# A graph layer and expert routing on one core: ScalarE makes the weighted one-hots of four more chunks

## The chip, the cores and the metric

The kernel runs on one core of a Trainium2 chip. The metric is the time of one execution on the device in microseconds (us), lower is better. Engines are named as in the profile: PE is TensorE (PEld its weight loads), DVE is VectorE, ACT is ScalarE, POOL is GpSimd, SP is the sync engine.

## The reference, cut to what matters

There are 3125 nodes with 256 features and 53125 weighted edges.

```
x = x + gnn(layernorm(x), src, dst, edge_weight, ...)
    # h = xn @ weight_l;  msgs = edge_weight * h[dst];  agg = segment_sum(msgs, src)
    # out = agg + bias_l + xn @ weight_r + bias_r
x = x + ffn(layernorm(x), ...)
    # top-1 of 8 experts, capacity 489 rows, relu MLP 256 -> 1024 -> 256, scaled by the probability
```

The change touches the segment sum alone: for each edge, a row of h is fetched, multiplied by the weight of the edge and added to its node.

## The kernel before

The nodes lie in 25 blocks of 128 (NB). The edges are cut into 6 chunks (SC = 6, numbered 0 to 5). Each chunk's edges are sorted by the block of their node, on the chip: DVE counts and ranks, builds one-hots of the ranks (L1167) and rows of records (L305), and PE multiplies them (L852) into a table. The table holds, for every block, a fixed number of tiles of 128 edges: POP = (2, 3, 3, 3, 3, 4) tiles for the six chunks, fewer for the last block (TAIL). Edges that don't fit are carried into the next chunk.

For a chunk s with a table, the blocks are summed one after the other, 25 blocks in 5 groups (g) of UN = 5 (u). For a block:

- ACT copies the indices of its tiles (`copy_idx`, L596). It waits until PE has summed the block five before it (`agg_done`), since indices, fetched rows and one-hots have room for five blocks.
- POOL issues one indirect DMA for each tile (L466), 128 rows of h of 1 KB each, once the indices are there.
- The weighted one-hot of each tile (128 edges x 128 nodes of the block: the edge's weight where the edge belongs to the node, else 0) is made in `hot`. In chunk 0 ACT makes it, in `first_hot` (L604 to L618) with three steps: absolute difference from the node number (L610), relu of one minus that (L614), and multiplication by the weight (L617). In chunks 1 to 5 DVE makes it, in one instruction a tile (`weighted_hot`, L1191). DVE's are made as soon as the block five before is added; ACT's right after the index copy.
- PE waits for the one-hots and for the fetched rows and multiplies them, one matmul a tile (`aggregate`, L872), then DVE adds the result to the nodes (L1201).

While a chunk is summed, the next one is sorted: in every one of its 25 slots, DVE and PE each do a share of the sort (`sort_step`), written out by hand: counting in the last five slots of the chunk before, ranking in slots 0 to 4, ten half pieces in chosen slots from slot 5 (HALF_SLOTS), and the table in slot 19 (slot 20 for chunk 1, whose sort starts five slots later). DVE's order in a slot is its share of the sort, the addition of the block, and then the one-hots of a block ahead. At the start of a chunk ACT makes the indices of blocks 0 and 1, then copies what is carried (`keep_carried`) and the next records (`next_records`), and then makes the indices of blocks 2 to 4. In this text blocks are numbered through all chunks: block 25 is the first of chunk 1, block 124 the last of chunk 4.

After chunk 5 come the second layer norm, the routing and the experts.

Of the kernel before, what the change touches and what calls it, by code (L numbers as in the profile page):

```python
# [26 lines left out]
P = 128  # L27
# [4 lines left out]
NB = -(-N_NODES // P)  # L32
# [5 lines left out]
SC = -(-EC // CC)  # L38
PAD = SC * CC - EC
EV = SC * CC  # L40
UN = 5
NG = NB // UN
# [5 lines left out]
POP = (2, 3, 3, 3, 3, 4)  # L48
# [3 lines left out]
TAB = tuple(NB * sum(POP[:s]) for s in range(SC + 1))  # L52
# [22 lines left out]
def graph_moe(nc, x, src, dst, edge_weight, weight_l, bias_l, weight_r, bias_r,  # L75
              gate_w, gate_b, w1, b1, w2, b2, h_rows, norm_rows, out):
    f32, f32r, bf16, f16 = mybir.dt.float32, mybir.dt.float32r, mybir.dt.bfloat16, mybir.dt.float16
    i32, u32 = mybir.dt.int32, mybir.dt.uint32
    ALU = mybir.AluOpType
    ACT = mybir.ActivationFunctionType  # L80
# [3 lines left out]
    def sb(name, shape, dt):  # L84
        return ctx.enter_context(nc.sbuf_tensor(name, shape, dt))
# [6 lines left out]
    def region(name, words):  # L92

        where[name] = -(-nc.sbuf_base // 32) * 32
        return sb(name, [P, words], mybir.dt.float32)
# [4 lines left out]
    def sem(name):  # L100
        return ctx.enter_context(nc.semaphore(name))

    with ctx:
# [24 lines left out]
        bias = sb("bias", [1, 2, D], f32)  # L128
# [29 lines left out]
        early = region("early", 2 * NB * D)  # L158
# [16 lines left out]
        odd = place("odd", parts["xnT"][1], 2 * D).bitcast(i32).rearrange("p (t d) -> p t d", t=2)  # L175
        over = place("over", parts["odd"][1], 4 * D).rearrange("p (i t d) -> p i t d", i=2, t=2)
        eps = sb("eps", [P, 1], f32)
        apart = sb("apart", [P, POP[0], P], f32)
        alike = sb("alike", [P, POP[0], P], f32)
        eps_root = sb("eps_root", [P, 1], f32)  # L180
        shift = sb("shift", [P, NB, 1], f32)
        stats = sb("stats", [P, UN, 6], f32)
# [76 lines left out]
        def used(banks, u):  # L259
# [7 lines left out]
            "total_ready base_ready var_ready std_ready ln_ready xn_ready tp_ready xt_ready hp_ready h_evac h_stored "  # L267

            "run_ready rec_ready calm row_ready xr_ready tail_ready rank_ready sort_used sort_done table_ready "
            "idx_ready hot_ready first_hot_ready agg_done acc_added "  # L270

            "x2_ready tp2_ready xt2_ready lg_ready lmax_ready exp_ready hote_ready pos_ready place_ready "
            "seat_done seats_ready from_ready row_from_ready x1_out "
# [6 lines left out]
        S = {n: sem(n) for n in names}  # L280
# [245 lines left out]
        def _(act):  # L526
# [66 lines left out]
            def copy_idx(Q, at, n, u, pop):  # L593

                act.wait_ge(Q["agg_done"], n * UN + (u + 1))
                act.activation(idx[:, u, 0:pop], t_dst[:, bass.ds(at + u * pop, pop)], ACT.Copy  # L596
                               ).then_inc(Q["idx_ready"], 1)

            def index_group(s, g, us=range(UN)):
                for u in us:  # L600
                    copy_idx(S, TAB[s] + g * (UN * POP[s]), g + s * NG, u, POP[s])
                    if u == s - 1:
                        act.activation(xr[:, u, :], xT[:, bass.ds(g * UN + u, 1), :], ACT.Copy
                                       ).then_inc(S["xr_ready"], 1)  # L604

            def first_hot(g, us):
                for u in us:
                    at = TAB[0] + g * (UN * POP[0]) + u * POP[0]
                    for j in range(POP[0]):
                        act.activation(apart[:, j, :], iota_node[:, :], ACT.Abs,  # L610
                                       bias=t_src[:, bass.ds(at + j, 1)], scale=-1.0)
                    act.drain()
                    for j in range(POP[0]):
                        act.activation(alike[:, j, :], apart[:, j, :], ACT.Relu, bias=1.0, scale=-1.0)  # L614
                    act.drain()
                    for j in range(POP[0]):
                        last = act.activation(hot[:, u * NJ + j, :], alike[:, j, :], ACT.Copy,  # L617
                                              scale=t_w[:, bass.ds(at + j, 1)])  # L618
                    last.then_inc(S["first_hot_ready"], 1)

            def index_and_hot(g):
                for u in range(UN):
                    index_group(0, g, (u,))
                    first_hot(g, (u,))

            def keep_carried(s):

# [11 lines left out]
            for s in range(SC - 1):  # L639
                act.wait_ge(S["table_ready"], s + 1)  # L640
                index_group(s, 0, range(0, 2))
                if s == 0:
                    act.wait_ge(S["h_stored"], NG * 16)
                    first_hot(0, range(0, 2))
                keep_carried(s)
                next_records(s + 1)
                index_group(s, 0, range(2, UN))
                if s == 0:
                    first_hot(0, range(2, UN))
                with act.Fori(1, NG) as g:  # L650
                    if s == 0:
                        index_and_hot(g)
                    else:
                        index_group(s, g)

            def more(s, k):
                act.wait_ge(R["table_ready"], k + 1)
# [121 lines left out]
        def _(pe):  # L779
# [73 lines left out]
                                         rhs=at_blk[:, c, :], start=False, stop=False)  # L853
                last.then_inc(S["sort_used"], 1)

            def aggregate(Q, n, u, tiles, fetched_tiles, own=None, first=False):
                pe.wait_ge(Q["acc_added"], n * UN + used(AG, u))
                if own is not None:

                    pe.wait_ge(S["xr_ready"], own)  # L860
                    for k in range(KD):
                        pe.matmul(b(AG[u])[:, 0:D], lhsT=xr[:, u, k * P:(k + 1) * P],  # L862
                                  rhs=wlr[:, k, D:2 * D], start=(k == 0), stop=False)
                    pe.matmul(b(AG[u])[:, 0:D], lhsT=ones_row[:, :], rhs=bias_sum[:, :],  # L864
                              start=False, stop=False)
                pe.wait_ge(Q["fetch"][u], fetched_tiles * 16)
                if first:
                    pe.wait_ge(S["first_hot_ready"], n * UN + (u + 1))
                else:
                    pe.wait_ge(Q["hot_ready"], n * UN + (u + 1) - (NB if Q is S else 0))  # L870
                for j in range(tiles):
                    last = pe.matmul(b(AG[u])[:, 0:D], lhsT=hot[:, u * NJ + j, :],  # L872
                                     rhs=fetched[:, u * NJ + j, :],
                                     start=(j == 0 and own is None), stop=(j == tiles - 1))
                last.then_inc(Q["agg_done"], 1)

            def sum_group(s, g, us=range(UN), last=False):

                for u in us:
                    tiles = TAIL[s] if last and u == UN - 1 else POP[s]  # L880
                    ahead = (NG * sum(POP[:s]) if u < UN - 1 else (NG - 1) * sum(POP[:s]) + sum(TAIL[:s]))
                    aggregate(S, g + s * NG, u, tiles, g * POP[s] + (ahead + tiles),
                              own=g + ((s - 1) * NG + 1) if u == s - 1 else None, first=(s == 0))

            for t in range(NB + 1):
                if t < NB:
# [106 lines left out]
            for t in range(NB + 2):  # L993
                g, u = t // UN, t % UN
# [76 lines left out]
        def _(dve):  # L1071
# [124 lines left out]
            def hot_block(s, g, u):  # L1196
                weighted_hot(S, TAB[s] + g * (UN * POP[s]), g + s * NG, u, POP[s])
# [124 lines left out]
            def add_and_next(s, t):  # L1322

                g, u = t // UN, t % UN
                add_block(S, g + s * NG, g, u)
                if g == NG - 1:
                    hot_block(s + 1, 0, u)
                elif s > 0:
                    hot_block(s, g + 1, u)

            for s in range(SC - 1):
                for t in range(NB):
# [258 lines left out]
```

## Time and profile before

| | us |
|---|---|
| median of 3 runs | 878.49 |
| lowest, highest run | 875.71, 883.93 |
| the profiled execution | 877.1 |
| its span, first to last instruction | 875.4 |

The span is what the trace covers; 1.7 us of the execution lie around it. Its mean granted TensorE clock is 0.885 of full speed. Busy time of an engine is the time in which it executes; what it waits for is told apart, with the instruction that ended the wait.

### The profile page before, as it was taken

How to read it: one execution, taken by the hardware profiler on the slowest of the kernel's cores; microseconds unless marked ns; L12 is line 12 of the kernel's file. 1: busy time of each engine (PE TensorE's matmuls, PEld its weight loads, DVE VectorE, ACT ScalarE, POOL GpSimd, SP SyncE). 2: the span in 40 equal slices, each digit the busy share in tenths (PEclk: the TensorE clock that was granted, in tenths of full speed). 3: DMA queues.
4: the chain of work that ended last, by engine and by line, in shares of the span. 5: the costliest groups of instructions: out<-in, count | busy, mean ns of one | idle time of the engine just before them, and what ended most of it. 6: DMA issues, size and time to landing. Idle time of an engine off the chain costs nothing.

```text
span 875.4 us, 14278 instructions
## 1 busy us (share of the span) xinstructions
PE 693.1 (79%) x4538; PEld 567.1 (65%) x4538; DVE 651.9 (74%) x1736; ACT 283.9 (32%) x706; POOL 528.7 (60%) x541
## 2 busy tenths in 40 slices
PE   4786885888778865987778856898775999999992
PEld 3573564676557643765456635676663999999991
DVE  5885998898899879988798855576654667776642
ACT  5569651000100010001000001232342666777750
POOL 6007766777777777777777777777703144444422
PEclk9795798799879998999699988877966999999996
DMA  7113322333333333333333345555525345545400
GB/s 231 62 62 93 107 81 86 105 95 100 107 104 97 104 108 103 102 99 107 102 108 98 104 142 166 169 163 163 168 76 143 104 129 136 141 106 126 93 10 8
DMA packets 52144, 96.41 MB, mean 110 GB/s; under 512 B 10404, under 2 KB 34932, under 8 KB 52084
## 3 DMA queue, kind: packets, MB, share of 16 engines
q0 software_dynamic: 27136, 64.67, 27.4%
q1 hardware_dynamic: 24660, 30.71, 10.7%
q8 instruction: 33, 0.54, 0.3%
q10 hardware_dynamic: 288, 0.26, 0.1%
q14 instruction: 27, 0.22, 0.1%
HBM read 83.06 MB, written 13.76 MB: 111 GB/s over the span
## 4 chain that ended last, share of the span: by engine, by line
PE 53%; DVE 30%; issue 8%; DVEq 3%; DMA 2%; POOL 2%; ACT 1%; ACTq 0%; POOLq 0%
PE bank L872 16%; DVE late L1167 7%; PE bank L1012 7%; PE bank L1013 7%; PE bank L1014 7%; PE ps_sort L852 7%; DVE late L305 6%; DVE early L1191 5%; DVE nodes L1201 3%; PE bank L862 2%; PE bank L806 2%; DVE steps L1098 2%; DVE rank L1139 2%; PE bank L864 1%; POOL landed L466 1%
## 5 line engine op out<-in xcount | busy, mean ns | idle before, releaser
L466 POOL DMA_INDIRECT landed<-h_rows,idx x440 | 429.5, 976 | 189.5 <-issue 118.8
L872 PE MATMUL bank<-landed,early 128*128 128x256 f32 x880 | 264.1, 448 | 78.3 <-issue 50.4
L872 PEld LDWEIGHTS bank<-landed,early 128*128 128x128 f32 x880 | 182.5, 220 | 133.4 <-issue 81.2
L596 ACT ACTIVATE idx<-t_dst 128x3 uint32 (+4 forms) x150 | 30.2, 203 | 430.1 <-PE bank L872 430.0
L852 PE MATMUL ps_sort<-late 125*128 125x150 bf16 x1650 | 123.3, 230 | 30.7 <-DVE late L1167 30.4
L852 PEld LDWEIGHTS ps_sort<-late 125*128 125x128 bf16 x1650 | 109.3, 98 | 53.5 <-DVE late L305 43.9
L1201 DVE TENSOR_TENSOR nodes<-nodes,bank 128x256 f32<-128x256 f32 x150 | 61.9, 413 | 91.9 <-PE bank L872 90.9
L1167 DVE TENSOR_SCALAR late<-iota_rank,rank 125x512 bf16<-125x512 f16 (+1 forms) x425 | 124.2, 360 | 0.0
L1191 DVE TENSOR_SCALAR early<-iota_node,t_src,t_w 128x128 f32<-128x128 f32 x400 | 115.2, 356 | 0.0
L490 POOL DMA_INDIRECT landed<-norm_rows,row_from x32 | 33.9, 1059 | 109.6 <-ACT row_from L721 59.5
L1533 DVE TENSOR_TENSOR hid<-early,hid 128x490 fp32r<-128x490 f32 x64 | 42.6, 666 | 47.5 <-ACT early L742 47.4
L505 POOL DMA_INDIRECT out_dram<-nodes,row_to x32 | 52.0, 1624 | 33.7 <-DVE nodes L1527 23.1
L305 DVE TENSOR_TENSOR late<-steps,bank 125x1200 bf16<-125x1200 bf16 (+1 forms) x50 | 65.7, 1315 | 0.0
L1012 PE MATMUL bank<-xnT,w_parts 128*128 128x490 f32 x128 | 49.8, 389 | 1.9 <-issue 1.9
L1013 PE MATMUL bank<-xnT,w_parts 128*128 128x490 f32 x128 | 49.7, 388 | 0.0
L1014 PE MATMUL bank<-xnT,w_parts 128*128 128x490 f32 x128 | 49.6, 387 | 0.0
L741 ACT ACTIVATE hid<-bank,b_cols 128x490 fp32r<-128x490 f32 x64 | 43.0, 671 | 12.4 <-PE bank L1014 7.2
L742 ACT ACTIVATE early<-bank,b_cols 128x490 f32<-128x490 f32 x64 | 42.5, 664 | 0.0
L1013 PE MATMUL bank<-w_parts_nodes,hid 128*128 128x256 f32 x128 | 36.3, 283 | 0.0
L1014 PE MATMUL bank<-w_parts_nodes,hid 128*128 128x256 f32 x128 | 36.3, 283 | 0.0
L1012 PE MATMUL bank<-w_parts_nodes,hid 128*128 128x256 f32 x128 | 36.3, 283 | 0.0
L1013 PE MATMUL bank<-w_parts_steps,hid 128*128 128x256 f32 x128 | 36.0, 281 | 0.0
(203 smaller groups left out, 1092.3 us busy)
## 6 DMA issues: line engine op xcount, KB each, us to landing
late<-in_L_ffn_w_dram SPq DMA_DIRECT2D x16, 1024.0 KB, 5.3
landed<-h_rows,idx POOLq DMA_INDIRECT x440
h_rows<-early SPq DMA_DIRECT2D x5, 640.0 KB, 3.4
norm_rows<-early SPq DMA_DIRECT2D x5, 640.0 KB, 3.6
nodes<-in_x_dram SPq DMA_DIRECT2D x4, 640.0 KB, 6.6
out_dram<-nodes SPq DMA_DIRECT2D x4, 640.0 KB
nodes<-in_x_dram SPq DMA_DIRECT2D x1, 512.0 KB
out_dram<-nodes SPq DMA_DIRECT2D x1, 512.0 KB
```

The lines of the kernel that those rows point to most:

```text
L305: return eng.tensor_tensor(at_blk[:, c0:c1, :].rearrange("p c (b i) -> p c b i", i=REC), in_blk[:, 0:NB * wide].rearrange("p (b c) -> p c ...
L466: pool.indirect_dma_start(fetched[:, u * NJ + j, :], None, h_rows, bass.IndirectOffsetOnAxis(ap=idx[:, u, j:j + 1], axis=0)).then_inc(Q["f ...
L505: pool.indirect_dma_start(out, bass.IndirectOffsetOnAxis(ap=row_to[0:rows, s, t:t + 1], axis=0), z_sb[0:rows, t, :], None, bounds_check=N_ ...
L741: act.activation(hid[:, 0, f, 0:EVEN], b(UP[f])[:, 0:EVEN], ACT.Relu, bias=bias_f)
L852: last = pe.matmul(ps_sort[:, j, 0:LW], lhsT=at_rank[:, c, j * P:(j + 1) * P], rhs=at_blk[:, c, :], start=False, stop=False)
L872: last = pe.matmul(b(AG[u])[:, 0:D], lhsT=hot[:, u * NJ + j, :], rhs=fetched[:, u * NJ + j, :], start=(j == 0 and own is None), stop=(j == ...
L1012: pe.matmul(outp, lhsT=left(0), rhs=right(0), start=first, stop=False)
L1013: pe.matmul(outp, lhsT=left(0), rhs=right(1), start=False, stop=False)
L1014: return pe.matmul(outp, lhsT=left(1), rhs=right(0), start=False, stop=last)
L1167: dve.tensor_scalar(at_rank[:, c, 0:SPAN[s] * P], iota_rank[0:EP, 0:SPAN[s] * P], rank[:, first + c:first + c + 1], None, ALU.is_equal).th ...
L1191: last = dve.tensor_scalar(hot[:, u * NJ + j, :], iota_node[:, :], t_src[:, bass.ds(at + (u * pop + j), 1)], t_w[:, bass.ds(at + (u * pop ...
L1201: dve.tensor_tensor(acc[:, g * UN + u, :], acc[:, g * UN + u, :], b(AG[u])[:, 0:D], ALU.add).then_inc(Q["acc_added"], 1)
```

## The change

ACT makes the one-hots of chunks 0 to 4, DVE those of chunk 5 alone. `first_hot` becomes `early_hot` with the chunk as a parameter; its relu is one instruction over all tiles of the block in place of one for each. `apart` and `alike` grow from two tiles to three. In chunks 1 to 4 ACT's order becomes that of chunk 0: the one-hots of a block right behind its index copy, those of a chunk's blocks 0 and 1 ahead of `keep_carried` and `next_records`, and those of blocks 2 to 4 behind their three index copies. PE waits on ACT's semaphore instead of DVE's in these chunks. DVE drops its one-hots in chunks 0 to 4, except the five of chunk 5's first group, made in the last five slots of chunk 4.

```diff
-            def first_hot(g, us):
+            def early_hot(s, g, us):
                 for u in us:
-                    at = TAB[0] + g * (UN * POP[0]) + u * POP[0]
-                    for j in range(POP[0]):
+                    at = TAB[s] + g * (UN * POP[s]) + u * POP[s]
+                    for j in range(POP[s]):
                         act.activation(apart[:, j, :], iota_node[:, :], ACT.Abs,
                                        bias=t_src[:, bass.ds(at + j, 1)], scale=-1.0)
                     act.drain()
-                    for j in range(POP[0]):
-                        act.activation(alike[:, j, :], apart[:, j, :], ACT.Relu, bias=1.0, scale=-1.0)
+                    act.activation(alike[:, 0:POP[s], :], apart[:, 0:POP[s], :], ACT.Relu, bias=1.0, scale=-1.0)
                     act.drain()
-                    for j in range(POP[0]):
+                    for j in range(POP[s]):
                         last = act.activation(hot[:, u * NJ + j, :], alike[:, j, :], ACT.Copy,
                                               scale=t_w[:, bass.ds(at + j, 1)])
-                    last.then_inc(S["first_hot_ready"], 1)
+                    last.then_inc(S["early_hot_ready"], 1)
...
                 index_group(s, 0, range(0, 2))
                 if s == 0:
                     act.wait_ge(S["h_stored"], NG * 16)
-                    first_hot(0, range(0, 2))
+                early_hot(s, 0, range(0, 2))
                 keep_carried(s)
                 next_records(s + 1)
                 index_group(s, 0, range(2, UN))
-                if s == 0:
-                    first_hot(0, range(2, UN))
+                early_hot(s, 0, range(2, UN))
                 with act.Fori(1, NG) as g:
-                    if s == 0:
-                        index_and_hot(g)
-                    else:
-                        index_group(s, g)
+                    index_and_hot(s, g)
...
-                if first:
-                    pe.wait_ge(S["first_hot_ready"], n * UN + (u + 1))
+                if early:
+                    pe.wait_ge(S["early_hot_ready"], n * UN + (u + 1))
                 else:
-                    pe.wait_ge(Q["hot_ready"], n * UN + (u + 1) - (NB if Q is S else 0))
+                    pe.wait_ge(Q["hot_ready"], n * UN + (u + 1) - ((SC - 1) * NB if Q is S else 0))
...
                 add_block(S, g + s * NG, g, u)
-                if g == NG - 1:
+                if g == NG - 1 and s == SC - 2:
                     hot_block(s + 1, 0, u)
-                elif s > 0:
-                    hot_block(s, g + 1, u)
```

## Rows read from the trace of the kernel before

**Rows 1.** The page, part 1: busy time, share of the span and instructions.

```profile
PE 693.1 (79%) x4538; PEld 567.1 (65%) x4538; DVE 651.9 (74%) x1736; ACT 283.9 (32%) x706; POOL 528.7 (60%) x541
```

**Rows 2.** Groups by line, POOL alone, from 138 to 514 and from 514 to 638 us.

```profile
L466 POOL DMA_INDIRECT landed<-h_rows,idx x293 | 287.7, 982 | 91.6 <-issue 76.7 <-ACT idx L596 14.9
...
L466 POOL DMA_INDIRECT landed<-h_rows,idx x98 | 93.5, 954 | 29.8 <-issue 28.6 <-ACT idx L596 1.2
```

**Rows 3.** Timeline of POOL in chunk 3 (start, duration, idle before).

```profile
388.29 0.95 POOL L466 DMA_INDIRECT landed<-h_rows,idx  x1 [0.30 <-issue]
```

**Rows 4.** Windows: instructions of L466 on POOL, then of L596 on ACT.

```profile
66.00:395.50 329.50, 246.06 (x249) 0.88 0.34 100
66.00:156.20 90.20, 62.96 (x64) 0.78 0.31 93
...
60.00:395.50 335.50, 19.34 (x97) 0.88 0.34 100
60.00:155.60 95.60, 5.83 (x31) 0.80 0.31 93
```

**Rows 5.** Groups by line, DVE, whole span: one-hots of ranks and of nodes.

```profile
L1167 DVE TENSOR_SCALAR late<-iota_rank,rank 125x512 bf16<-125x512 f16 (+1 forms) x425 | 124.2, 360 | 0.0
L1191 DVE TENSOR_SCALAR early<-iota_node,t_src,t_w 128x128 f32<-128x128 f32 x400 | 115.2, 356 | 0.0
```

**Rows 6.** Timeline of ACT in chunk 0, one block of two tiles.

```profile
82.17 0.19 ACT L596 ACTIVATE idx<-t_dst 128x2 uint32 x1
82.26 0.68 ACT L610 ACTIVATE apart<-iota_node,t_src 128x128 f32<-128x128 f32 x2
83.01 0.51 ACT L614 ACTIVATE alike<-apart 128x128 f32<-128x128 f32 x2
83.66 0.69 ACT L617 ACTIVATE early<-alike,t_w 128x128 f32<-128x128 f32 x2
84.26 0.19 ACT L596 ACTIVATE idx<-t_dst 128x2 uint32 x1
```

**Rows 7.** Groups by line and form, ACT, whole span.

```profile
L610 ACT ACTIVATE apart<-iota_node,t_src 128x128 f32<-128x128 f32 x50 | 17.2, 390 | 0.0
L561 ACT ACTIVATE early<-bank 128x256 f32<-128x256 f32 x25 | 9.5, 380 | 5.3 <-PE bank L797 5.1
L733 ACT ACTIVATE xnT<-ps_sort 128x512 fp32r<-128x512 f32 x16 | 8.7, 600 | 10.3 <-PE ps_sort L1021 10.3
```

**Rows 8.** Timeline, 136 to 156 us, ACT and POOL where chunk 1 begins.

```profile
136.15 0.20 ACT L596 ACTIVATE idx<-t_dst 128x3 uint32<-128x3 f32 x1 [1.52 <-PE bank L872]
...
136.95 0.20 ACT L596 ACTIVATE idx<-t_dst 128x3 uint32<-128x3 f32 x1 [0.29 <-PE bank L872]
...
137.16 0.94 POOL L466 DMA_INDIRECT landed<-h_rows,idx  x1 [2.68 <-ACT idx L596]
...
137.81 0.20 ACT L596 ACTIVATE idx<-t_dst 128x3 uint32<-128x3 f32 x1
...
144.70 0.95 POOL L466 DMA_INDIRECT landed<-h_rows,idx  x1 [0.31 <-issue]
...
155.34 0.20 ACT L596 ACTIVATE idx<-t_dst 128x3 uint32 x1 [13.83 <-PE bank L872]
```

**Rows 9.** Timelines of DVE and POOL, 186 to 192 us.

```profile
186.27 1.92 DVE L1167 TENSOR_SCALAR late<-iota_rank,rank 125x512 bf16<-125x512 f16 x7
186.31 2.00 POOL L466 DMA_INDIRECT landed<-h_rows,idx  x1 [0.30 <-issue]
...
188.43 0.86 DVE L1191 TENSOR_SCALAR early<-iota_node,t_src,t_w 128x128 f32<-128x128 f32 x3
188.61 0.98 POOL L466 DMA_INDIRECT landed<-h_rows,idx  x1 [0.30 <-issue]
...
190.52 2.47 DVE L1167 TENSOR_SCALAR late<-iota_rank,rank 125x512 bf16<-125x512 f16 x8
191.15 0.94 POOL L466 DMA_INDIRECT landed<-h_rows,idx  x1 [0.30 <-issue]
```

More of the change, by code:

```diff
@@ L177, in graph_moe @@
         eps = sb("eps", [P, 1], f32)
-        apart = sb("apart", [P, POP[0], P], f32)
-        alike = sb("alike", [P, POP[0], P], f32)
+        apart = sb("apart", [P, max(POP[:-1]), P], f32)
+        alike = sb("alike", [P, max(POP[:-1]), P], f32)
         eps_root = sb("eps_root", [P, 1], f32)
@@ L269, in graph_moe @@
             "run_ready rec_ready calm row_ready xr_ready tail_ready rank_ready sort_used sort_done table_ready "
-            "idx_ready hot_ready first_hot_ready agg_done acc_added "
+            "idx_ready hot_ready early_hot_ready agg_done acc_added "
             "x2_ready tp2_ready xt2_ready lg_ready lmax_ready exp_ready hote_ready pos_ready place_ready "
@@ L612, in first_hot, with index_and_hot @@
                     act.drain()
-                    for j in range(POP[0]):
-                        act.activation(alike[:, j, :], apart[:, j, :], ACT.Relu, bias=1.0, scale=-1.0)
+                    act.activation(alike[:, 0:POP[s], :], apart[:, 0:POP[s], :], ACT.Relu, bias=1.0, scale=-1.0)
                     act.drain()
-                    for j in range(POP[0]):
+                    for j in range(POP[s]):
                         last = act.activation(hot[:, u * NJ + j, :], alike[:, j, :], ACT.Copy,
                                               scale=t_w[:, bass.ds(at + j, 1)])
-                    last.then_inc(S["first_hot_ready"], 1)
-            def index_and_hot(g):
+                    last.then_inc(S["early_hot_ready"], 1)
+            def index_and_hot(s, g):
                 for u in range(UN):
-                    index_group(0, g, (u,))
-                    first_hot(g, (u,))
+                    index_group(s, g, (u,))
+                    early_hot(s, g, (u,))
             def keep_carried(s):
@@ L854, in sort_half, with aggregate @@
                 last.then_inc(S["sort_used"], 1)
-            def aggregate(Q, n, u, tiles, fetched_tiles, own=None, first=False):
+            def aggregate(Q, n, u, tiles, fetched_tiles, own=None, early=False):
                 pe.wait_ge(Q["acc_added"], n * UN + used(AG, u))
@@ L882, in sum_group @@
                     aggregate(S, g + s * NG, u, tiles, g * POP[s] + (ahead + tiles),
-                              own=g + ((s - 1) * NG + 1) if u == s - 1 else None, first=(s == 0))
+                              own=g + ((s - 1) * NG + 1) if u == s - 1 else None, early=(s < SC - 1))
             for t in range(NB + 1):
```

## The prediction

> **What bounds the kernel now.** I read the busy times first. No engine is full: PE 79%, DVE 74%, POOL 60% of the span [rows 1]. DVE in the middle of the kernel looks like the natural limit, and the change takes a large item from it, so the question is whether anything waits for DVE there. The chain of waits gives no clear answer; it hops between PE, DVE and short issue times. So I took each engine alone, by stretches.
>
> POOL decides. From 137.2 us, where chunk 1's first gather starts [rows 8], to 637 us it issues 391 gathers (293 and 98), and it never stops. Each is followed by the same 0.30 us [rows 3], which the view calls issue, or an index copy when one happened in between; 76.7 + 14.9 us over 293 gathers is 0.31 us each [rows 2], so none of that idle time is a real wait (the window's first gather carries 2.7 us of an earlier one). A gather with that time costs 0.95 + 0.30 = 1.25 us at its shortest [rows 3], and (287.7 + 91.6 - 2.4) / 293 = 1.29 us on average in chunks 1 to 4. A block of three tiles is thus 3.8 to 3.9 us of POOL. All else in these stretches has to be read against that pace.
>
> How far ahead of POOL are the indices? I counted [rows 4]. By 395.5 us 97 index copies were done, for blocks 0 to 96. POOL had started 249 gathers: 49 for chunk 0, 73 for chunk 1, 73 for chunk 2, and 54 of chunk 3, which is 18 blocks, so it was in block 92 (blocks 75 to 92). The copy for block 96 came four blocks early; block 96 begins some 12 us later. By 155.6 us, early in chunk 1, it was closer: 31 copies, the last for block 30, and POOL had just started the 64th gather, the last of block 29. There the copy was less than 1 us ahead of its use, and still no gap came.
>
> In chunk 0 there are gaps from block 18 on, while sums come late; the last and longest, 2.68 us, ends with the first gather of block 25 [rows 8]. In those slots DVE builds rank one-hots and records for chunk 1, and has no node one-hots to make, so the change takes nothing from it there.
>
> **The change part by part.** The sum is made against the profiled execution, 877.1 us (875.4 and 1.7 around it), which is 1.4 us under the median of the three runs.
>
> DVE loses 300 of its 400 node one-hots: 300 x 0.356 = 107 us as listed, 300 x 0.29 = 86 us of its time, since neighbours overlap (115.2 / 400) [rows 5]. Its slots get about 0.85 us shorter (three of them take 0.86 us [rows 9]). PE, which in chunk 1 runs far behind the gathers because DVE is late, catches up sooner. All of it lies beside POOL's 3.8 us a block. Worth: 0. That holds as long as POOL has indices, and it had them even with the slower DVE.
>
> ACT gains four chunks of one-hots. A block of two tiles takes 84.26 - 82.17 = 2.09 us, index copy and register work included [rows 6]. The third tile adds one more difference (0.68 for two against 0.39 for one: +0.29 [rows 6, 7]) and one more product (+0.30 likewise). The relu over 384 columns has no row; the nearest are a copy of 256 columns, 0.38 us, and one of 512, 0.60 us [rows 7], and I take the middle, 0.49, in place of 0.51 for the two relus of before. So a block is 2.09 + 0.29 + 0.30 - 0.02 = 2.66 us, with bounds 2.55 and 2.77. In one block of five the own features are copied too (0.42 us): 2.74 us on average against POOL's 3.8. ACT would be 71% busy in these chunks and has 1.1 us to spare a block. In total it gains about 100 x 2.46 = 246 us, from 284 to some 530 us. Worth: 0 while the index copies stay ahead.
>
> The Trainium skill, ScalarE: Activation LUTs, on table sets, puts an ACTIVATE without pointer operands at 186 ns plus 0.833 ns a column; by that the relu takes 0.51 us and the block 2.68 us. No row shows this size, and the sum stays at 0 either way.
>
> The new order on ACT is the risk. Behind every block's one-hots stands the next index copy, and POOL waits for that. In steady state a copy is held back by at most one or two blocks of ACT work, 2.7 to 5.4 us, against a lead of some 12 us. At a chunk's start it is tighter: the one-hots of blocks 0 and 1 now stand before `keep_carried`, `next_records` and the copies of blocks 2 to 4. In chunk 1 that is: copy for block 26 done at 137.15; two one-hot groups of about 2.5 us each, 142.2; carried part and records, 0.75 us (the 0.86 us from the start of one copy to the next, 136.95 to 137.81 [rows 8], less about 0.1 for the copy itself), 142.9; then the copies for blocks 27 to 29, the first done at about 143.0 in place of 138.0. POOL wants block 27 at 144.70 [rows 8], and a copy reaches it in 0.8 us (136.35 to 137.16 [rows 8]), so 143.9 is the latest. One microsecond is left. With the relu at its upper bound 0.8 us is left. Worth: 0, bound +1. The next three copies: one-hots of blocks 27 to 29 end at 150.7, ahead of the copy for block 30. That one hangs on PE's sum of block 25, which came at 155.3 [rows 8] after DVE's counting for chunk 2 in five slots; each of these slots is now 0.8 us shorter, so it should come at 151 to 153. At the starts of chunks 2 to 4 the lead is larger, and the cost again 0.
>
> In chunk 0 the merged relu saves ACT about 0.1 us a block; the gaps there come from sums that are late behind the sort. Worth 0. Head (0 to 66 us), chunk 5 and all after it keep their instructions and POOL's pace. Worth 0.
>
> What is left is POOL's own duration. 9 of the 440 gathers take 1.84 to 2.00 us in place of 0.95. Each lies on a run of DVE's rank one-hots and ends with it or just after, as the one at 186.31 to 188.31 us does [rows 9]. Eight of them are in chunks 1 to 4, on 40 such runs. Other gathers start inside such a run and take 0.94 us, as at 191.15. The mean gather is 982 ns in chunks 1 to 4 and 954 ns in chunk 5, where DVE builds no rank one-hots and fewer node one-hots [rows 2]: 293 x 28 ns = 8 us is all that DVE can be charged with. The runs stay, all 40. What goes are the node one-hots, and a gather that starts on three of these takes 0.98 us [rows 9]. So their share is a few hundredths a gather, at most 2 us in all. Which run catches a gather depends on how they fall in time, and that will be dealt anew: 8 hits may become 3 or 14. Worth: 0, from -8 to +6.
>
> The Trainium skill, SBUF — State Buffer, on who interferes with whom, says that a VectorE tensor-scalar instruction in a two-port mode and GpSimd, which writes the descriptors of its DMAs, exclude each other: whichever comes first holds the ports for its whole instruction. That speaks against doing the one-hots on VectorE at all, and for this change. The trace bears out blocking for 9 gathers, and not for most: gathers under the one-hots at 188.43 and 190.52 ran on. What the rule would give is the second rival.
>
> Sum: 877.1 + 0 = 877; halfway to the median of the runs, I say 878.
>
> **The rivals.**
> 1. Forecast: POOL keeps its pace, the time stays. 878, from 872 to 884.
> 2. The two engines' blocking goes with the one-hots (faster). DVE is idle more, fewer gathers are caught, and mean gathers in chunks 1 to 4 fall to chunk 5's 954 ns: -8 us, 869. For it: the difference of the means is there. Against it: the long ones all lie on rank one-hots, which stay.
> 3. The runs and the gathers fall into step (slower). Freed of node one-hots, DVE's slot with an eight-long run is records, run and addition, about 1.3 (189.2 to 190.5) + 2.45 + 0.3 (188.2 to 188.5) = 4.1 us [rows 9], and 3.7 with seven: near POOL's 3.8. If the run's start then keeps meeting the gather's start, nearly each of the 40 runs costs 1.0 us in place of 8: 20 hits are +12 us, 889. It is slower by over 1% from 17 hits on. Against it: a hit shifts POOL by 1.0 us and so ends the step.
> 4. ACT becomes the pacer (slower). That needs 3.9 us a block, 1.2 us over my count, or a lead used up at every chunk start. At 4.1 us a block: 100 x 0.25 = 25 us, 902. Against it: chunk 0 shows the very instructions.
> 5. DVE did hold back POOL in a way that the gaps don't show, or the change lets chunk 1 start earlier (faster, 865). I find no row for it: what holds that start are slots in which DVE makes no node one-hots.
>
> **How the numbers follow.** Chances: forecast 0.79, rival 2 0.08, rival 3 0.06, rival 4 0.03, rival 5 0.04. A measurement of this kernel can hardly tell a change under 1% from none. With the outer parts of the forecast's own spread: faster by over 1% 0.11, within 1% 0.80, slower 0.09. The range takes the forecast with the port bounds and reaches near rival 2: 870 to 884.
>
> **What would show it.** In the profile after: L1191 only 100 times and DVE busy near 560 us; ACT near 530 us, with 2.6 to 2.8 us from index copy to index copy; POOL from about 137 us on with 0.30 us before every gather, and 391 gathers in about 500 us; the idle time of DVE before L1201 longer. Wrong would be any gap of POOL with an index copy as its end in chunks 1 to 4 (first place to look: block 27), or a mean gather far from 0.98 us.

## The result, and the profile after

The changed kernel takes 869.65 us (median of 4 runs, 867.03 to 869.93), the kernel before 879.49 us on the same chip. The ratio is 0.989, with a 95% interval from 0.985 to 0.993. A second measurement gave 868.97 against 877.25 us, 0.990 (0.987 to 0.992). The change makes the kernel about 1% faster, where no change was forecast: the time lies just under the range.

The busy times of the page after answer to [rows 1]:

```profile
PE 678.4 (78%) x4538; PEld 559.2 (64%) x4538; DVE 580.1 (67%) x1436; ACT 517.6 (60%) x1381; POOL 519.5 (60%) x541
```

The work moved as counted: ACT 284 to 518 us (530 was said), DVE 652 to 580 (560 was said). But POOL, from which nothing was taken and nothing moved, lost 9 us too. Its groups by line, from 138 to 503.8 us (chunks 1 to 4) and from 504 to 628 us (chunk 5), answer to [rows 2]:

```profile
L466 POOL DMA_INDIRECT landed<-h_rows,idx x292 | 277.0, 949 | 89.0 <-issue 76.2 <-ACT idx L596 12.8
...
L466 POOL DMA_INDIRECT landed<-h_rows,idx x98 | 93.9, 959 | 29.8 <-issue 27.1 <-ACT idx L596 2.7
```

A gather of chunks 1 to 4 takes 949 ns on average instead of 982; the idle time before it is 89.0 / 292 = 0.305 us in place of 0.31. 293 x 33 ns = 9.7 us. Chunk 5, where DVE makes the one-hots in both kernels, has not gained (954 to 959). From block 25's first gather to the end of the last one, the trace has 136.64 to 627.32 = 490.7 us after and 137.16 to 637.11 = 500.0 us before: 9.3 us less. The first gather of chunk 1 comes 0.5 us earlier, and the stretch behind the last gather is 2.0 us longer (240.3 against 238.3; in the other traces of this study it lies between 237.3 and 242.3, with no pattern that I could find). 9.3 + 0.5 - 2.0 = 7.8 us, the difference of the spans, 875.4 and 867.6.

So what is shorter in this pair of traces are the gathers themselves. In the trace of before, 8 gathers of chunks 1 to 4 take 1.84 to 2.00 us; in the trace after, none does. The one long gather of chunk 0 is still there (1.95 us at 121.65 us, before at 122.17). It starts 1.05 us into a run of eight rank one-hots that DVE makes for chunk 1:

```profile
121.65 1.95 POOL L466 DMA_INDIRECT landed<-h_rows,idx  x1 [1.07 <-ACT idx L596]
...
120.60 2.18 DVE L1162 TENSOR_SCALAR late<-iota_rank,rank 125x512 bf16<-125x512 f16 x8
```

DVE makes no node one-hots in those slots, before or after. The same gather is long in 17 of the 18 traces of this study (all but that of early_sort, where chunk 1's sort lies elsewhere). So a run can hold a gather without node one-hots too; what follows is about chunks 1 to 4.

ACT's new order did what was worked out for it. This is its timeline at the start of chunk 1, and POOL's first gather of block 27 (compare [rows 8]):

```profile
136.43 0.20 ACT L596 ACTIVATE idx<-t_dst 128x3 uint32<-128x3 f32 x1 [0.29 <-PE bank L867]
136.54 0.97 ACT L610 ACTIVATE apart<-iota_node,t_src 128x128 f32<-128x128 f32 x3
137.58 0.52 ACT L613 ACTIVATE alike<-apart 128x384 f32<-128x384 f32 x1
138.17 0.98 ACT L616 ACTIVATE early<-alike,t_w 128x128 f32<-128x128 f32 x3
...
142.27 0.38 ACT L596 ACTIVATE idx<-t_dst 128x3 uint32<-128x3 f32 x3
...
151.66 0.20 ACT L596 ACTIVATE idx<-t_dst 128x3 uint32 x1 [1.44 <-PE bank L867]
```

```profile
144.14 0.94 POOL L466 DMA_INDIRECT landed<-h_rows,idx  x1 [0.30 <-issue]
```

A one-hot group takes 139.06 - 136.54 = 2.52 us, the relu of 384 columns 0.52. The copy for block 27 is done at 142.45; 0.8 us on it could be used, and POOL comes to it at 144.14. That leaves 0.9 us, where 1.0 was forecast. And the copy for block 30 is there at 151.9, before 155.5, since DVE's counting ended sooner.

### The profile page after: what moved, and what is told of

Its sections match the earlier page's. It is cut to its first block, busy times and chain, and to the rows that moved or that the text cites. A ratio compares the mean times of both kernels' runs of the same rounds, so it can differ in the third digit from the quotient of the medians.

```text
span 867.6 us, 15333 instructions
## 1 busy us (share of the span) xinstructions
PE 678.4 (78%) x4538; PEld 559.2 (64%) x4538; DVE 580.1 (67%) x1436; ACT 517.6 (60%) x1381; POOL 519.5 (60%) x541
## 4 chain that ended last, share of the span: by engine, by line
PE 58%; DVE 17%; issue 13%; POOL 4%; DVEq 3%; DMA 3%; ACT 1%; ACTq 0%; POOLq 0%
PE bank L867 19%; PE ps_sort L847 9%; PE bank L1007 7%; PE bank L1008 7%; PE bank L1009 7%; POOL landed L466 4%; DVE late L1162 3%; DVE nodes L1196 2%; DVE late L305 2%; PE bank L857 2%; PE bank L801 2%; DMA landed<-h_rows,idx 2%; DVE steps L1093 1%; PE bank L859 1%; DVE early L1186 1%
## 5 line engine op out<-in xcount | busy, mean ns | idle before, releaser
L466 POOL DMA_INDIRECT landed<-h_rows,idx x440 | 420.1, 955 | 188.1 <-issue 115.7
L867 PE MATMUL bank<-landed,early 128*128 128x256 f32 x880 | 256.7, 435 | 112.9 <-issue 81.4
L867 PEld LDWEIGHTS bank<-landed,early 128*128 128x128 f32 x880 | 174.7, 212 | 171.3 <-issue 116.2
L1162 DVE TENSOR_SCALAR late<-iota_rank,rank 125x512 bf16<-125x512 f16 (+1 forms) x425 | 127.6, 370 | 0.0
L847 PEld LDWEIGHTS ps_sort<-late 125*128 125x128 bf16 x1650 | 112.3, 98 | 23.5 <-DVE late L305 14.2
L596 ACT ACTIVATE idx<-t_dst 128x3 uint32 (+4 forms) x150 | 29.5, 200 | 162.8 <-PE bank L867 162.0
L616 ACT ACTIVATE early<-alike,t_w 128x128 f32<-128x128 f32 x350 | 115.9, 391 | 16.4
L610 ACT ACTIVATE apart<-iota_node,t_src 128x128 f32<-128x128 f32 x350 | 114.8, 388 | 0.0
L613 ACT ACTIVATE alike<-apart 128x384 f32<-128x384 f32 (+1 forms) x125 | 62.7, 502 | 9.0
L748 ACT ACTIVATE nodes<-bank,seat_prob 128x256 f32<-128x256 f32 x32 | 13.4, 471 | 50.6 <-PE bank L1009 50.6
L1008 PE MATMUL bank<-w_parts_nodes,hid 128*128 128x256 f32 x128 | 36.2, 283 | 0.0
```

The costliest lines, as they stand in the source:

```text
L466: pool.indirect_dma_start(fetched[:, u * NJ + j, :], None, h_rows, bass.IndirectOffsetOnAxis(ap=idx[:, u, j:j + 1], axis=0)).then_inc(Q["f ...
L610: act.activation(apart[:, j, :], iota_node[:, :], ACT.Abs, bias=t_src[:, bass.ds(at + j, 1)], scale=-1.0)
L613: act.activation(alike[:, 0:POP[s], :], apart[:, 0:POP[s], :], ACT.Relu, bias=1.0, scale=-1.0)
L847: last = pe.matmul(ps_sort[:, j, 0:LW], lhsT=at_rank[:, c, j * P:(j + 1) * P], rhs=at_blk[:, c, :], start=False, stop=False)
L1008: pe.matmul(outp, lhsT=left(0), rhs=right(1), start=False, stop=False)
L1162: dve.tensor_scalar(at_rank[:, c, 0:SPAN[s] * P], iota_rank[0:EP, 0:SPAN[s] * P], rank[:, first + c:first + c + 1], None, ALU.is_equal).th ...
```

## The experiments

"Long" is a gather over 1.5 us in chunks 1 to 4 of the traced execution. The ratios are to the kernel before on the same chip, in brackets the 95% interval. They rest on four to ten executions of each kernel, on two for shift3, two_scalar, two_ahead and shift2_split; of each kernel's executions one is traced.

| run | what it is | long | ratio |
|---|---|---|---|
| (before) | first trace | 8 | 1 |
| before_again | the same kernel | 8 | 0.998 (0.996 to 1.000) |
| (after) | first trace | 0 | 0.989 (0.985 to 0.993) |
| after_again | the same kernel | 0 | 0.990 (0.987 to 0.992) |
| act_shadow | DVE's one-hots used, ACT's made as well | 5 | 1.002 (0.996 to 1.007) |
| extra_hot | after, with idle one-hots on DVE | 2 | 1.002 (1.000 to 1.005) |
| flat_same | after, with two reductions in their place | 0 | 0.998 (0.996 to 1.001) |
| extra_flat | the same, a little longer | 0 | 0.997 (0.993 to 1.002) |
| three_flat | three reductions | 0 | 0.995 (0.993 to 0.998) |
| shift1 | after, one small instruction before each run | 2 | 0.998 (0.994 to 1.002) |
| shift2 | two | 36 | 1.059 (1.052 to 1.065) |
| shift3 | three | 38 | 1.070 (1.065 to 1.075) |
| two_scalar | two, of another kind | 26 | 1.033 (1.027 to 1.040) |
| two_ahead | two, in front of the records | 34 | 1.057 (1.052 to 1.063) |
| shift2_split | two, and one inside the run | 24 | 1.042 (1.037 to 1.048) |
| shift2_drain | two, and a drain of DVE | 0 | 0.991 (0.987 to 0.994) |
| before_drain | before, with a drain of DVE | 0 | 0.999 (0.996 to 1.001) |
| early_sort | after, chunk 1 sorted earlier | 0 | 0.987 (0.984 to 0.989) |

**Is it ACT, or DVE?** act_shadow is the changed kernel with DVE's one-hots back and in use, while ACT writes its own into a scratch tile.

```diff
-                        last = act.activation(hot[:, u * NJ + j, :], alike[:, j, :], ACT.Copy,
+                        last = act.activation(hot[:, u * NJ + j, :] if s == 0 else pad[:, j, :], alike[:, j, :], ACT.Copy,
...
-                if g == NG - 1 and s == SC - 2:
+                if g == NG - 1:
                     hot_block(s + 1, 0, u)
+                elif s > 0:
+                    hot_block(s, g + 1, u)
```

> DVE makes the node one-hots of chunks 1 to 5 as in the kernel before, and PE uses these; ACT does all of its new work too, but writes it into a scratch tile. Theory P (DVE's node one-hots move the start of its rank one-hot runs about against the gathers, and some gathers are caught for a whole run): ACT's load changes nothing, 3 to 13 long gathers (over 1.8 us) in chunks 1 to 4, time as the kernel before, 874 to 884. Rival A (the new kernel is faster by something ACT does, its order or its earlier or later index copies): the time falls to 866 to 871, long gathers near none.

1.002, with 5 long gathers. What ACT does gives nothing by itself, and costs nothing that the interval of half a percent can tell; the gain comes from what DVE no longer does.

**Is it that DVE is less busy, or the one-hots themselves?** Three kernels give DVE its busy time back in the changed kernel. extra_hot makes one-hots of the same form into spare memory; the other two do reductions, which read one tensor, in the same place.

```diff
                 if g == NG - 1 and s == SC - 2:
                     hot_block(s + 1, 0, u)
+                if (s == 0 and g == NG - 1) or (0 < s < SC - 2) or (s == SC - 2 and g < NG - 1):
+                    for j in range(3):       # extra_hot
+                        dve.tensor_scalar(spare[:, 3 * u + j, :], iota_node[:, :], eps[:, 0:1], eps[:, 0:1], ALU.is_equal, ALU.mult)
+                    for j in range(2):       # extra_flat: 368, flat_same: 310
+                        dve.tensor_reduce(pad[:, 2 * (s * NB + t) + j:2 * (s * NB + t) + j + 1], iota_rank[:, 0:368], AX.X, ALU.max)
```

> The changed kernel, with DVE kept as busy as before: behind each addition, where it made three node one-hots, it does two reductions of 128x368 into scratch, together some 0.86 us; a reduction reads one tensor and writes one number a partition. Theory P (what counts is DVE's lateness, which moves its runs against the gathers): long gathers come back, 3 to 13 in chunks 1 to 4, mean gather 970 to 995 ns, 873 to 884 us. Rival Q (the node one-hots themselves, by the ports they use, held the gathers): none or one, mean gather about 950 ns, 866 to 871 us.

> The changed kernel, with DVE again doing three one-hots of 128x128 a block where it did them before, in the same form (two scalars from a tile, equality and product), but into spare memory; ACT's are the ones used. It differs from the run with two reductions a block in what kind of instruction keeps DVE busy. Theory Q (node one-hots on DVE bring the long gathers): 4 to 12 long gathers in chunks 1 to 4, mean gather 970 to 990 ns, 873 to 884 us. Theory P' (only the exact start of a run against a gather counts, the critical places being 0.04 and 0.36 us after the run's start): the same, since the timing is that of the kernel before. If the time stays at 866 to 871 with no long gather, both fall, and the cause lies in who makes the one-hots PE waits for.

> As the run with two reductions of 128x368, but of 128x310 each, so that they take the 0.77 us of three node one-hots from start to start instead of 0.89 us, and DVE's timing is that of the kernel before. Theory P' (the exact place counts): gathers fall at 0.04 and 0.36 us after a run's start again, and 3 to 12 are long, 872 to 884 us. Theory Q (the node one-hots' kind counts, not the place): gathers at these places too, but none or one long, 866 to 873 us.

extra_flat: no long gather, though DVE is at least as late as before. My first theory, that lateness alone shifts the runs onto the gathers, fell. extra_hot has 2 long gathers, fewer than I said, and loses the whole gain; against flat_same on the same chip it is 875.76 to 872.17 us. Its traced execution is the fastest of its ten (872.04 us), so two need not be its usual number.

To separate kind from place I took every gather that starts from 0.03 to 0.20 or 0.30 to 0.47 us after the start of a run of rank one-hots, in chunks 1 to 4 (all long gathers of the kernels without small instructions start there; the bounds are drawn around them). In the four traces with node one-hots on DVE (before twice, act_shadow, extra_hot) there are 49 such gathers: 23 long, 26 slightly longer (0.97 to 1.12 us). In the six without (after twice, early_sort, extra_flat, flat_same, three_flat) there are 69: none long, 49 slightly longer. So in these kernels the place is needed and isn't enough. The nearest pair tells least: extra_hot has 2 long of 12 and the three kernels with reductions 0 of 33, which by itself could be chance. Most of the 23 come from the kernels whose one-hots on DVE are in use, 21 of 37; why idle ones hold fewer is open. Here is one of each, timelines of act_shadow and of the changed kernel:

```profile
284.53 1.00 POOL L467 DMA_INDIRECT landed<-h_rows,idx  x1 [0.30 <-issue]
285.83 1.99 POOL L467 DMA_INDIRECT landed<-h_rows,idx  x1 [0.30 <-issue]
...
285.79 1.92 DVE L1163 TENSOR_SCALAR late<-iota_rank,rank 125x512 bf16<-125x512 f16 x7
```

```profile
347.03 0.95 POOL L466 DMA_INDIRECT landed<-h_rows,idx  x1 [0.30 <-issue]
...
347.00 2.35 DVE L1162 TENSOR_SCALAR late<-iota_rank,rank 125x512 bf16<-125x512 f16 x7
```

Both gathers start 0.03 to 0.04 us after the start of a run of seven. In the first, DVE goes through in 1.92 us and the gather ends 0.12 us behind it, as all 23 long ones do. In the second, the gather takes its 0.95 us and DVE's run grows to 2.35. In each case one of the two waits.

three_flat asks whether the number of instructions did it (three in place of two, each as long as a one-hot).

```diff
+                    for j in range(3):
+                        dve.tensor_reduce(pad[:, 3 * (s * NB + t) + j:3 * (s * NB + t) + j + 1], iota_rank[:, 0:187], AX.X, ALU.max)
```

> The changed kernel with three reductions of 128x187 a block on DVE, each as long as one node one-hot (0.26 us from start to start). If the number and length of the instructions ahead brings the held gathers: 3 to 12 long ones in chunks 1 to 4, 873 to 880 us. If it is the kind (the two-port tensor-scalar form of the one-hots): none or one, 869 to 873 us, as with two reductions.

No long gather, 0.995. Number and length of the instructions are not it; of what was tried, the kind is left.

None of the reduction kernels gets back to 0.99, though nothing is long in chunks 1 to 4 of their traces. Their gathers take 950 to 962 ns on average in these chunks (947 to 951 in the changed kernel), and POOL stands still in chunk 1 for 2.0 us (flat_same, three_flat) to 3.8 us (extra_flat), because sums and so index copies are late. From chunk 1's first gather to the end of the last one they take 494.4 to 496.8 us, the changed kernel 490.7 and 491.0, the kernel before 500.0 and 502.5. So 3.4 to 6.1 us of the gain are there only because DVE is earlier, and by the ratios it is more, 0.5 to 0.9% of the time. That no gather is held is thus only one part of the gain; the other is that DVE, freed of the one-hots, delivers the sums in time for the faster gathers.

**What holds a gather?** The small instructions were meant to move the run against the gathers by some hundredths.

```diff
                 record_rows(...).then_inc(S["row_ready"], 1)
+                if s > 1:
+                    for j in range(2):       # shift1: 1, shift3: 3
+                        dve.tensor_tensor(pad[0:1, 50 * j + 10 * (s - 1) + h:50 * j + 10 * (s - 1) + h + 1], eps[0:1, :], iota_node[0:1, 0:1], ALU.add)
                 for c in range(c0, c1):
```

> The changed kernel with one DVE addition of one number between the records and the run of rank one-hots, in the 40 half pieces of chunks 2 to 5; it puts each run's start some 0.08 us later. In the changed kernel most gathers start 0.50, 0.60 or 0.75 us after the run; they would now start 0.42, 0.52, 0.67 after it. Theory P: gathers that started at 0.41 and 0.42 took 1.00 to 1.03, so a few hundredths more, few or no long ones, 867 to 874 us. Rival Q: no change, 866 to 871.

> As shift1, with two such additions, some 0.15 us: the gathers at 0.50 after the run's start would be at about 0.35, where in the kernel before 0.36 and 0.37 were caught (1.94 us). Theory P: long gathers in many of the 20 runs of seven, 5 to 20 of them, 873 to 888 us. Rival Q (the position doesn't matter, the node one-hots did): none or one, 866 to 871.

> Three small additions between records and run, where one gave 2 long gathers and 871 to 876 us, two gave 36 and 927. If more of them hold more: 30 or more long ones, 920 us or above. If only two (an even number) did it, by some alternation in DVE: 0 to 5, 870 to 878.

shift1 has two long gathers and takes 874.46 us, just over the 867 to 874 of theory P, so a single small instruction in each of the 40 half pieces already loses most of the gain. shift2 and shift3 went far past what place alone can do: 36 and 38 long gathers in 40 runs, 2.2 to 3.0 us each, at places from 0.66 us before a run's start to 0.42 us behind it. The groups by line of shift2, POOL from 136 to 563 us, and one of its runs in the timelines:

```profile
L467 POOL DMA_INDIRECT landed<-h_rows,idx x293 | 338.9, 1157 | 91.7 <-issue 79.5 <-ACT idx L597 12.1
```

```profile
275.05 0.21 DVE L1164 TENSOR_TENSOR pad<-eps,iota_node 1x1 f32<-1x1 f32 x2
275.19 2.17 DVE L1166 TENSOR_SCALAR late<-iota_rank,rank 125x512 bf16<-125x512 f16 x8
...
275.16 3.02 POOL L467 DMA_INDIRECT landed<-h_rows,idx  x1 [0.30 <-issue]
```

Idle time is the same as ever. In shift1 the 293 gathers take 281.1 us, so here they are longer by 338.9 - 281.1 = 57.8 us, about the 56.6 us by which the span is longer (926.8 against 870.2). The run of eight takes 2.17 us, undisturbed, and the gather ends 0.8 us behind it; gathers that start 0.1 us or more ahead of the run and are held end 0.12 us behind it. Where the other 0.7 us come from is open. (In the changed kernel the same run takes 2.3 to 2.6 us.)

Then the kind and the place of the two instructions, and one inside the run:

> As shift2, with the two small additions made by an instruction that reads one tensor (tensor_scalar) in place of two. In shift2 nearly all runs held a gather to their end (32 long ones, mean 2.6 us), whatever its place. If reading two tensors from SBUF right ahead of the run does it: few or none long, 866 to 876 us. If any two short instructions ahead of the run do it: 20 to 36 long, 910 to 935 us.

> The two small additions of shift2 stand ahead of the records (a 1.2 to 1.4 us instruction) instead of between the records and the run. The run starts as late as in shift2. If the delay of the run did it in shift2: 20 to 36 long gathers, 910 to 935 us. If it is what stands right ahead of the run: few or none, 866 to 876 us.

> shift2 (two small additions between records and run: 36 gathers held to the run's end, 927 us) with one more small addition inside the run, ahead of its fifth one-hot. Theory: a held gather is let in where DVE's stream of two-port instructions is broken; the long gathers get shorter, 1.3 to 2.0 us in place of 2.6, and the time falls to 885 to 905 us. Rival: the run is held as one, whatever stands in it: 920 to 930 us. Third: the number of small instructions decides whether gathers are caught at all; then few are, 867 to 880 us.

```diff
# two_scalar
-                        dve.tensor_tensor(pad[...], eps[0:1, :], iota_node[0:1, 0:1], ALU.add)
+                        dve.tensor_scalar(pad[...], eps[0:1, :], 1.0, None, ALU.add)
# shift2_split, in the loop over c
+                    if s > 1 and c == c0 + 4:
+                        dve.tensor_tensor(pad[...], eps[0:1, :], iota_node[0:1, 0:1], ALU.add)
```

Neither of the two special conditions is needed. Reading one tensor gives 26 long ones (and 904 us, under the 910 that I gave that branch), and two_ahead, where a record instruction of 1.2 to 1.4 us stands between them and the run, 34. It isn't what stands right ahead of the run, nor two operands. two_ahead came out as its forecast for a later start of the run; that reading falls with the next experiment, where the run starts later still. The instruction in the middle of the run lets nothing in: held gathers are still 2.2 to 3.0 us long, only fewer (24), and the time, 914.59 us, lies in none of the three ranges that I gave.

**Does emptying DVE's pipeline help?** In shift2 and in the kernel before:

```diff
+                if s > 1:
+                    dve.drain()
                 for c in range(c0, c1):
```

> shift2 with a drain of DVE between the two small additions and the run. If what is in flight or queued up when the run starts decides whether gathers are held: 0 to 3 long ones, 868 to 875 us. If only the count of instructions or the later start of the run decides: 25 or more, above 910 us.

> The kernel before with a drain of DVE between records and run, in the 40 half pieces of chunks 2 to 5. By the first theory the held gathers go without moving any one-hots: 0 to 2 long ones in place of 8, mean gather 0.950 to 0.965 us, 867 to 872 us. If the drain doesn't matter: 4 to 12 long, 873 to 881 us.

For the gathers, wholly. shift2_drain has the same small instructions and a drain behind them: no long gather, 0.991 in place of 1.059. before_drain keeps the one-hots on DVE, and all 8 are gone in its trace. The groups by line, POOL, of shift2_drain (138 to 504 us) and of before_drain (138 to 507 us):

```profile
L467 POOL DMA_INDIRECT landed<-h_rows,idx x293 | 278.3, 950 | 91.7 <-issue 78.0 <-ACT idx L597 13.7
```

```profile
L466 POOL DMA_INDIRECT landed<-h_rows,idx x291 | 277.7, 954 | 91.8 <-issue 80.4 <-ACT idx L596 11.4
```

With the drain, the run of before_drain starts 0.10 us behind the end of the records; without it, it starts 0.08 us ahead of that end. So the drain also starts the run later (0.18 us, and 0.15 us in shift2_drain), but that isn't how it works: from 0.66 us before a run's start to 0.42 us behind it, where 36 of 40 gathers of shift2 are held, shift2_drain has 32 gathers and none is long. Yet before_drain gains nothing that its interval can tell from zero (0.999, 873.64 us, where 867 to 872 were said), though its gathers are nearly as short as in the changed kernel (954 ns against 949). Its chunk 1 takes 94.9 us from first to last gather, as before, with 3.2 us of gaps such as this one on POOL:

```profile
213.97 0.94 POOL L466 DMA_INDIRECT landed<-h_rows,idx  x1 [2.55 <-ACT idx L596]
```

It is block 45's first gather. The faster gathers run into the late index copies; before, the held gathers had covered that. And the copies are later than they were: counted from chunk 1's first gather, block 45's is done at 77.5 us, in the kernel before at 74.9. Behind that stand the drain's own time on DVE (0.18 us in each of chunk 1's ten half pieces) and DVE's ten runs, 23.8 us together in place of 22.3, since now they wait for the gathers. Its chunks 2 to 4 are shorter, 4.8 us in sum, and the whole gather phase is 495.3 us against 500.0 and 502.5 in the two traces of before. The time shows less of that than the trace: in this trace the stretch behind the gathers is 242.3 us, 4 us more than before; why is open.

**A version that is faster than both.** What is left in POOL's time are the gaps of chunk 0 (six gaps, 7.2 us beyond the usual 0.30 in the changed kernel). early_sort moves chunk 1's counting into slot 0 and spreads its half pieces.

```diff
-FIRST_SLOT = (0, UN) + (0,) * (SC - 2)
-HALF_SLOTS = (None, (10, 11, 12, 13, 14, 15, 16, 17, 18, 19)) + ...
+FIRST_SLOT = (0, 1) + (0,) * (SC - 2)
+HALF_SLOTS = (None, (6, 7, 9, 10, 11, 13, 14, 15, 17, 18)) + ...
-                if s == 1 and t < UN:
-                    count_group(1, t, blk_const, run_const)
-                    if t == UN - 1:
-                        totals(1)
+                if s == 1 and t == 0:
+                    for k in range(NG):
+                        count_group(1, k, blk_const, run_const)
+                    totals(1)
```

> The changed kernel with chunk 1's sort moved ahead inside chunk 0: DVE counts all five groups in slot 0 (PE adds them up there), ranks in slots 1 to 5, and the half pieces stand in slots 6, 7, 9, 10, 11, 13, 14, 15, 17, 18 in place of 10 to 19; table in slot 19. In the changed kernel POOL stood still for 7.2 us in chunk 0 (five gaps, all ended by late index copies, since sums waited behind ten half pieces in a row). If that is the cause of these gaps, they fall to 0 to 3 us and the time by 4 to 8 us, to 0.975 to 0.985 of the kernel before. If the gaps come from elsewhere, or the early counting delays the first sums as much, the time stays at 0.988 to 0.993.

866.04 us, 0.987 (0.984 to 0.989), beside 868.97 for the changed kernel. That is between the two forecasts, and less than hoped: the gaps fell from 7.2 to 6.2 us only, and from chunk 0's first gather to chunk 1's it takes 68.1 us in place of 70.4. Of these 2.3 us, 1.0 is the long gather of chunk 0, which is gone, and hardly more than 1.0 comes from the gaps. The sort of chunk 1 still sets the pace there.

The repeats:

> The changed kernel once more, beside the kernel before on the same chip. If the time that was measured first holds: 0.985 to 0.993 of the kernel before. The theory that caught gathers (held over a run of rank one-hots) make the difference wants none or one long gather in chunks 1 to 4 in this second trace too, and a mean gather near 0.950 us; if the first trace was luck, several.

> The kernel before once more, for a second trace of it. The theory of caught gathers wants 4 to 12 long gathers in chunks 1 to 4 and a mean gather of 0.970 to 0.990 us. If there are none or one and the span is still 870 us or more, the difference of the two kernels has another cause.

Both came out as the theory of held gathers wanted, with 0 and 8 long ones and means of 951 and 989 ns over chunks 1 to 4. In the second trace of before the same places turn up (0.04 and 0.37 us behind a run's start), and the groups by line from 138 to 503.8 us read:

```profile
L466 POOL DMA_INDIRECT landed<-h_rows,idx x283 | 280.3, 990 | 88.6 <-issue 73.5 <-ACT idx L596 15.2
```

## Why the prediction was wrong, step by step

- POOL sets the pace: right. shift2 shows it best: longer gathers went into the time almost one to one. DVE's load is hidden: right only while gathers are held. Where they aren't and DVE stays loaded, POOL stands still in chunk 1 for 2.0 to 3.8 us (the three kernels with reductions, before_drain), so the 0 for DVE's part failed too.
- ACT's added work costs nothing: right, with its sizes (2.52 us a group of one-hots against 2.5, 2.73 from copy to copy in the loop against 2.66, 0.9 us left at block 27 against 1.0).
- DVE's busy time ends at 580 us, not near 560 (its own sum, 652 - 86, gives 566). The node one-hots went as counted (115.2 to 27.7 us). But the rank one-hots grew from 124.2 to 127.6 us, since now DVE lets gathers in, and the rest is that the one-hots had overlapped DVE's instructions before and behind them.
- The step that failed is the last term of the sum, POOL's own duration: "Worth: 0, from -8 to +6". It was worth -9.3 us in the trace. The value was wrong, and its bound a little too small. The bound's 8 us came from the means 982 and 954, but chunk 5, which gave the 954, is not free of node one-hots: DVE makes 88 of them in its 123 us, against 312 in the 377 us of chunks 1 to 4. In the changed kernel the mean of chunks 1 to 4 is 949. The reasoning that failed is that long gathers lie on rank one-hots, "which stay", that the node one-hots' own share is "at most 2 us", and that the number of hits is merely dealt anew. The runs show, for chunks 1 to 4, that with node one-hots a slot earlier in DVE's stream a run of rank one-hots holds 23 of 49 gathers at the critical places, and without them 0 of 69; and that DVE, rid of them, is also early enough for the faster gathers. The second rival, 869 us by the mean gather of chunk 5, was the outcome, and had a chance of 0.08. That its number is met so well is in part luck: the gathers' stretch lost 9.3 us, and 2.0 us behind the last gather, whose cause is open, brought the difference back to 7.8. The prediction's own sign of being wrong, a mean gather far from 0.98 us, is what came. That the means of the chunks differed should have weighed more than my reading of which instruction lay on top.
- The third rival, that the freed runs fall into step with the gathers, is half true: in the trace after, gathers meet the runs at a few fixed places over and over (0.50 us behind the start at 9 of the 40 runs). But in chunks 1 to 4 none of these places holds a gather; only the one of chunk 0 is held, at 1.05 us.
- The sentence of the Trainium skill that spoke against the one-hots on VectorE (SBUF — State Buffer, who interferes with whom) pointed the right way. The trace agrees in that one of the two engines waits for the other's instructions: 1.92 and 1.99 us in one case, 0.95 and 2.35 in the other. The prediction missed the second kind. It counted gathers that ran on as not blocked, but the run at 190.52 us took 2.47 us [rows 9], and 2.17 to 2.18 us is what a run of eight takes where it doesn't wait. The sentence speaks of one instruction, 0.27 us of such a run. Most gathers that start in a run are done long before it ends; the long ones wait to its end, and the sentence doesn't say when.

What stays open is the mechanism by which instructions further up DVE's stream decide. It isn't number alone (three reductions hold nothing, though one small instruction gave 2 held gathers and two gave 36), nor that they read two tensors (two_scalar), nor that they stand next to the run (two_ahead); a drain ahead of the run ends it. That suggests something in flight or queued in DVE, which was not shown. It stays unexplained that two instructions of one number do more than three one-hots.

## What to carry to other kernels

When a GpSimd queue of indirect DMAs paces a kernel, look at the spread of its durations, not only at the gaps: the group's mean against its minimum (982 against 942 ns here) bounds what VectorE costs it. Moving such work to ScalarE brought that back here. A drain ahead of a row of tensor-scalar instructions ended the held gathers too, but by itself it won nothing in the time (0.999), since VectorE became no earlier. And when one thing that holds up a paced engine is taken away, the next one is close (here the index copies), so the gain has to be measured.

## What the runs showed of the hardware

- An indirect DMA of 128 rows of 1 KB occupies POOL for 0.946 us (median), with 0.30 us to the next. Beside a row of seven or eight DVE tensor-scalar instructions (512 columns, f16 to bf16) it mostly takes 0.95 to 1.1 us and stretches the row from 1.91 to some 2.1 to 2.35 us (of seven). Or it is held to the end of the row, or 0.8 us beyond it, and takes 1.6 to 3.0 us.
- Two DVE instructions of a single number in each of 40 such slots, 0.21 us together, brought the span to 926.8 us, where one of them gave 870.2; with a drain behind the two it was 867.7.
- ACT: a relu of 128x384 f32 takes 0.52 us; the difference with a per-partition bias, three in a row of 128x128, 0.97 us.
